# A unit's softmax maxima: from the split tile to the query stack's rows by twelve direct transfers

### Which function is being tuned?

```python
K = jnp.einsum('bse,hed->bhsd', xk, Wk)
V = jnp.einsum('bse,hed->bhsd', xv, Wv)
Q = jnp.einsum('bqe,hed->bhqd', xq, Wq)
scores = jnp.einsum('bhqd,bhkd->bhqk', Q, K)
...
att = jax.nn.softmax(scores / jnp.sqrt(jnp.asarray(sk, scores.dtype)), axis=-1)
out = jnp.einsum('bhqk,bhkd->bhqd', att, V)
```

### What does the change do?

Before, a unit's three parts of 16x128 go to a scratch tensor in memory by three stores, SyncE waits for them, and one load brings them back into three rows of the stack, in four heads of 512 queries. After, each of the twelve pairs of head and part is moved on its own: four partitions of `mparts`, 128 elements each, go into 512 elements of one stack row. The scratch tensor and the semaphore of the stores are gone. SyncE's last wait, GpSimd's wait before it writes `mparts` again, and TensorE's wait count the twelve transfers.

```diff
@@ move_maxima (SyncE)
-                a, g, qc = PLANS[run].units[u]
-                w = g * NC + qc
-                max_out, max_in = sem(f"max_out_{run}"), sem(f"max_in_{run}")
+                _, g, qc = PLANS[run].units[u]
+                max_in = sem(f"max_in_{run}")
                 sp.wait_ge(sem(f"max_split_{run}"), START + u + 1)
-                for part in range(3):
-                    sp.dma_start(scr_m[a - 1, part, w:w + 1, :].rearrange("o (w q) -> (o w) q", q=P),
-                                 mparts[:, part, :]).then_inc(max_out, 16)
-                sp.wait_ge(max_out, START + u * 48 + 48)
-                sp.dma_start(stackQ[g % 2][QROWS:QROWS + 3, :, qc * CH:qc * CH + CH],
-                             scr_m[a - 1, :, w:w + 1, :].rearrange("t o (j q) -> t (o j) q", q=CH))\
-                  .then_inc(max_in, 16)
-                sp.wait_ge(max_in, START + u * 16 + 16)
+                for j in range(4):
+                    for part in range(3):
+                        sp.dma_start(stackQ[g % 2][QROWS + part:QROWS + part + 1, j, qc * CH:qc * CH + CH],
+                                     mparts[R * j:R * j + R, part, :]).then_inc(max_in, 16)
+                sp.wait_ge(max_in, START + u * 192 + 192)
@@ split_max (GpSimd)
-                pool.wait_ge(sem(f"max_out_{run}"), START + u * 48)
+                pool.wait_ge(sem(f"max_in_{run}"), START + u * 192)
@@ attend (TensorE)
                     if kt == 0:
-                        pe.wait_ge(sem(f"max_in_{run}"), START + 16 * (u + 1))
+                        pe.wait_ge(sem(f"max_in_{run}"), START + 192 * (u + 1))
```

More of the change, by code:

```diff
@@ L345 @@
              "fw_in", "out_done", "q2_out", "q3_out", "h2_out", "x_out", "s_out", "y_out"]
-    + [f"{n}_{r}" for n in ("max_out", "max_in") for r in RUNS]
+    + [f"{n}_{r}" for n in ("max_in",) for r in RUNS]
     + [f"{n}_{half}" for n in ("kv_in", "q_in") for half in range(2)]
@@ L485, in build @@
         xTq, hbq = (xT, xTs), (hb, z)
-        scr_m = nc.dram_tensor("scr_m", [3, 3, NG * NC, 4 * CH], BF16, kind="Internal").ap()
         weights_later = []
```

### Where does the old version spend its time?

The page is one execution under the profiler, slowest core; times in us unless marked ns, Lnnn a source line. Parts: engine busy times, 40 slices in busy tenths (PEclk is TensorE's granted clock), DMA queues, the critical chain, the costliest instruction groups (busy, mean ns, idle before and its releaser), DMA issues.

```text
span 2337.4 us, 33497 instructions
## 1 busy us (share of the span) xinstructions
PE 2160.2 (92%) x11786; PEld 826.8 (35%) x11786; DVE 1740.9 (74%) x3304; ACT 1214.6 (52%) x1357; POOL 297.2 (13%) x468
## 2 busy tenths in 40 slices
PE   4859999999989999999999889589999999999898
PEld 2532333333333333333333244323333333332465
DVE  6459888887677989898887557578888888883321
ACT  2323566655544666666664533116666666667111
POOL 2431114212231000000000003200000000000000
PEclk8977999999999999999999899869999999999899
DMA  7875041503014105023001304233005031000100
GB/s 210 193 260 74 2 58 18 71 5 46 22 33 81 22 2 74 1 27 48 2 34 41 64 19 129 81 68 53 2 1 74 2 57 19 1 2 1 41 18 18
DMA packets 96973, 115.34 MB, mean 49 GB/s; under 512 B 11872, under 2 KB 80371, under 8 KB 96435
## 3 DMA queue, kind: packets, MB, share of 16 engines
q1 hardware_dynamic: 95730, 110.37, 23.0%
q0 software_dynamic: 1088, 2.89, 0.5%
HBM read 70.43 MB, written 43.06 MB: 49 GB/s over the span
## 4 chain that ended last, share of the span: by engine, by line
PE 79%; DVE 12%; issue 3%; DMA 2%; ACT 2%; SPq 1%; POOL 1%; POOLq 0%; DVEq 0%; ACTq 0%
PE ps L1378 22%; PE ps L1356 20%; PE ps L1410 18%; DVE mxb L1806 7%; PE ps L1532 4%; PE ps L1289 3%; PE ps L1541 2%; PE ps L1296 1%; PE ps L1238 1%; PE ps L1388 1%; PE ps L1475 1%; PE ps L1246 1%; PE ps L1279 1%; DMA scr_v<-arena 1%; PE ps L1290 1%
## 5 line engine op out<-in xcount | busy, mean ns | idle before, releaser
L1806 DVE TENSOR_REDUCE mxb<-ps 128x1 f32<-128x512 f32 (+4 forms) x2304 | 1355.2, 646 | 141.2 <-PE ps L1356 117.5
L1072 ACT ACTIVATE arena<-ps 128x1024 f32<-128x1024 f32 (+4 forms) x1152 | 1076.7, 985 | 681.5 <-PE ps L1410 679.9
L1356 PE MATMUL ps<-arena 96*128 96x512 bf16 (+2 forms) x2688 | 778.2, 347 | 40.3 <-DVE mxb L1806 26.4
L1410 PE MATMUL ps<-arena 99*128 99x512 bf16 (+3 forms) x2304 | 647.5, 374 | 7.7 <-DMA arena<-scr_m 7.0
L1378 PE MATMUL ps<-arena 128*32 128x512 f32 (+4 forms) x4608 | 598.5, 592 | 3.0 <-POOL arena L919 1.7
L1356 PEld LDWEIGHTS ps<-arena 96*128 96x128 bf16 x2688 | 216.7, 98 | 641.7 <-issue 513.7
L1410 PEld LDWEIGHTS ps<-arena 99*128 99x128 bf16 (+1 forms) x2304 | 213.1, 99 | 246.5 <-ACT arena L1072 36.2
L857 POOL CAST mparts<-mneg 16x128 bf16<-16x128 f32 x48 | 13.5, 281 | 1195.0 <-DVE mneg L1820 1185.0
L1378 PEld LDWEIGHTS ps<-arena 128*32 128x32 f32 (+1 forms) x4608 | 91.1, 108 | 200.4 <-issue 171.6
L1532 PE MATMUL ps<-xT,arena 128*128 128x512 f32 x192 | 85.8, 608 | 1.2 <-ACT xT L1006 1.2
L819 POOL TENSOR_TENSOR rs<-ve,mhalf 128x4 f32<-128x4 f32 (+1 forms) x34 | 35.2, 1035 | 384.7 <-DVE ve L1715 235.4
(11 more groups left out here) (230 smaller groups left out, 1332.3 us busy)
## 6 DMA issues: line engine op xcount, KB each, us to landing
arena<-scr_k SPq DMA_DIRECT2D x72, 256.0 KB, 8.7
arena<-scr_q SPq DMA_DIRECT2D x60, 256.0 KB, 13.1
scr_v<-arena SPq DMA_DIRECT2D x12, 1024.0 KB, 5.7
arena<-scr_v SPq DMA_DIRECT2D x12, 1024.0 KB, 18.2
scr_k<-arena SPq DMA_DIRECT2D x36, 256.0 KB, 3.3
scr_q<-arena SPq DMA_DIRECT2D x36, 256.0 KB, 2.3
arena<-scr_q SPq DMA_DIRECT2D x48, 64.0 KB, 2.4
scr_m<-mparts SPq DMA_DIRECT2D x144, 4.0 KB, 1.4
```

The costliest lines, as they stand in the source:

```text
L1072: act.activation(probs[2 * (s % 2) + pair][0:kn, :, c0:CH], ps[0:kn, 2 * pair:2 * pair + 2, c0:CH], ACT.Exp, scale=scales[plan.units[u][0] ...
L1356: mm = pe.matmul(ps[:, b, at:at + n], sq[0:QROWS, j, q0:q0 + P], sk[0:QROWS, j, kb * CH:kb * CH + n], start=True, stop=not masked)
L1410: mm = pe.matmul(ps[0:kn, j, c0:CH], sk[0:QROWS + 3, j, kt * P:kt * P + kn], sq[0:QROWS + 3, j, qc * CH + c0:qc * CH + CH], start=True, st ...
L1806: dve.tensor_reduce(dst, ps[:, b, 0:nj * n].rearrange("p (j n) -> p j n", j=nj), AX.X, ALU.max).then_inc(ring_free, 1)
```

### How long did it take before?

| what | value |
|---|---|
| median of 3 runs | 2339.38 us (2335.96 to 2342.9) |
| the profiled execution's own time | 2339.38 us |
| its span in the profile | 2337.4 us |
| TensorE busy | 2160.2 us, 92% |
| VectorE busy | 1740.9 us, 74% |
| ScalarE busy | 1214.6 us, 52% |
| GpSimd busy | 297.2 us, 13% |
| chain that ended last: TensorE | 79% |
| chain that ended last: transfers | 2%, the SyncE queue 1% |
| SyncE waiting at L664 for the three stores | 54.5 us in 48 times |

### What was expected?

The prediction took TensorE to bound the attention loops. Longer waits at the first run's last unit and the second run's start summed to plus 0.5 to 3.3 us, likeliest 1.8, on 2339.38: 2341 us, range 2336 to 2347.

### Faster or slower?

New time over old: 1.0364, so slower.

The kernel takes 2421.87 us after the change (4 runs, 2421.07 to 2424.57) against 2337.67 us before in the same measurement (4 runs, 2333.29 to 2342.9). The ratio is 1.0364, 95% interval 1.0346 to 1.0383: slower by 84 us. The range forecast, 2336 to 2347 us, missed it, and "no change" was wrong.

The account below looks back on a forecast made before the run.

Parts of the forecast that it names:

- no change: Whole kernel: the time stays within 0.3%, chance 0.84, against 0.04 for faster and 0.12 for slower.
- Everywhere else the transfers end in time: Apart from the last unit of the first run, where TensorE idles 7.04 us, no unit waits for its maxima.
- the start of run 2: Stores begin 5.63 us before the first score product; a 4.4 us chain fits, one of 6.4 us adds 0.8 us.
- The issue of one transfer: On the one queue, each of twelve issues takes 0.25 us like the load or 0.42 us like the stores.
- 4.4 to 6.4 us: New chain of the maxima: twelve issues of 3.0 to 5.0 us plus 1.4 us of landing, against 3.95 us before.
- The landing: End of the chain of transfers: one landing of about 1.4 us stays, one round trip through memory goes.
- The grown wait at the last unit of run 1: At the first run's last unit, TensorE's wait of 7.04 us grows by 0.5 to 2.5 us.
- The way to slower: Transfers at 0.8 us each make an 11 us chain, exceeding many units' lead: about 2360 us; slower had chance 0.12.
- GpSimd's longer wait and the busier queue: GpSimd's wait ends before the next maxima in most units; loads behind start 1 to 2 us later, with room.

### Why was the prediction wrong?

**The main cause.** TensorE waited for the maxima, which the transfers bring into the query stack, at 19 units and not at one, 37.6 us more in all, and its matmuls then took 45.0 us more, 33.2 of them in run 2, where the granted clock fell to half behind many of these waits; together 82.6 us of the 82.2 us by which the span grew. The waits come from the chain of the twelve transfers, 8.4 us from first issue to use where the old one took 3.95, against a lead of 6.6 us from a unit's first issue to its first score product in the middle of run 2. With the same twelve transfers and the maxima turned two steps earlier in run 2 the kernel took 2356.08 us and not 2421.87, while that longer lead alone left the kernel before at 2343.28. With the old transfers and the maxima turned one or two steps later in run 2 it took 2446.21 us.

**"Everywhere else the transfers end in time": true of the kernel before, no argument for the one after.** The failed step is that a wait which doesn't show was taken as plenty of room. The forecast computed the room at two places, the last unit of run 1 and the start of run 2. In the middle of run 2 the first store stands at 1640.94 and the unit's first score product at 1647.54, so the old chain of 3.95 us had only 2.65 us to spare. Fifteen units of run 2 and four of run 1 have this lead of 4 steps, and the timeline of one would have shown it.

**The issue of one transfer was priced at 0.25 to 0.42 us, by its neighbours; it took 0.61 us with its gap.** The term "4.4 to 6.4 us" for the chain measured 8.4 us. The stores went to memory and the load came from it; the new transfers have both ends in the core's own memory, for which the profile before had no row. The form was the difference, not the number alone: twelve stores of the same four partitions to memory were issued in 0.295 us each, and with them and one load back the chain was 6.6 us and the kernel took 2345.48 us. Both misses had to meet: a chain of 6.4 us would still have fitted, as the one of 6.6 us did. The landing, about 1.4 us after the last issue by the forecast, was the smaller matter: TensorE starts 1.1 us after the last issue's end.

**The grown wait at the last unit of run 1** was forecast at 0.5 to 2.5 us and measured 4.5 us (11.52 against 7.04). The mechanism was right, the size was off through the same price. At the start of run 2, 0.8 us at most was forecast and 2.58 us measured.

**The way to slower was named but priced too low.** A chain of 11 us was to exceed the lead of many units and give 2360 us, 21 us more than before. A chain of 8.4 us gave 2422. The 2360 us named no number of units and no wait at each: the added waits alone were 37.6 us. And the clock, a term at nothing without a reason, was left out: TensorE had run with the granted clock at 1.00 from 1620 to 2160 us, and a wait of 1.6 us was followed by a stretch in which the granted clock of a 10 us window was 0.67. Units that lost only their wait grew by 1.8 us, units where the clock fell too by 5.0 to 6.7 us, and there were eight of these against six. The Trainium skill, "TensorE: Matmul & The Clock Gate", section "HAM oscillation — how this bites in real kernels", tells of a kernel in which each wait for a transfer brings the clock to half so that the next matmuls run cold. This trace agrees for eight of these fourteen units: eight value products took 1.07 us at full clock and 1.94 us behind a wait.

**GpSimd's longer wait and the busier queue** (GpSimd now waits for the whole move before it writes the parts again, and SyncE is held longer) were forecast to cost nothing, and they cost little: with twelve more stores behind the old move, GpSimd's wait at 19.8 us against 18.4 us after the change and the queue held for 8.8 us at the last unit of run 1 against 8.4 us, the kernel took 2341.19 us, ratio 1.0020 (1.0004 to 1.0035).

**What stays open.** Between the last unit of run 1 and the first split of run 2, the stretch grew by 3.8 us (249.6 against 245.9 us), with a granted clock of 0.83 against 0.85; no run shows why. Nor is it shown why the clock fell behind eight of the waits in run 2 and not behind the other six: the eight were 1.60 to 1.97 us long, the six 1.60 to 1.70. With the longer lead, the twelve transfers still take 13 us more than the old move with that lead. The profile of the kernel with both, taken in its fastest run, shows 5.6 us of waits; where the rest lies in its slower runs is not shown.

### What carries over to other kernels?

Before lengthening a chain that shows no wait, read from the timeline how much it has to spare at each kind of place where it is awaited; a plan that leads by a constant leaves the same small room at many units, and the cost starts all at once when that room is used up: a chain of 6.6 us against a lead of 6.6 us cost 8 us, one of 8.4 us cost 84. Trading a round trip for more transfers pays only if all their issues and the one landing behind them are shorter than the old chain; here they were 7.4 and 1.1 us against 3.95. So price the issue by a row of the same form, with both ends in the same memories. Where TensorE has been busy without a break, a new wait can cost more than itself: here the span grew by 2.2 times the added waiting, and with the old move and the shorter lead by 2.3 times. The Trainium skill, "DMA: Bandwidth & Descriptors", section "Rules for kernel authors", says to join many small transfers into one large one; this case agrees: the same 12 KB went through memory and back in 3.95 us with three stores and in 6.6 us with twelve.

### What did the hardware show that I had not expected?

- Issue time followed the two ends of a transfer more than its bytes (medians on the SyncE queue): 0.573 us for 1 KB from the core's own memory into one of its rows, 0.577 us for 1 KB into four of its partitions, 0.295 us for the same 1 KB to memory, 0.42 us for 4 KB out of 16 partitions to memory, 0.25 us for the load of 12 KB.
- Issue time can be most of a chain: 7.4 of 8.4 us. The Trainium skill, "DMA: Bandwidth & Descriptors", section "Issuing engines are not separate DMA queues", calls the time to initiate a transfer "usually small relative to the DMA itself"; for transfers this small the measurement says otherwise, 0.573 us of issue each and 1.1 us from the end of the last issue to TensorE's start.
- At one unit a pause of 1.60 us, after more than ten microseconds of unbroken work, was followed by a fall of the granted clock to half; at the next one a pause of 1.67 us left it at 1.00.
